# Moving two of the first conversions of the Chebyshev layer from VectorE to ScalarE

## What was changed

Slots 6 and 7 are converted by ScalarE instead of VectorE, and slot 8 by VectorE instead of ScalarE. ScalarE's order becomes `copy_xt(3)`, `convert(6)`, `copy_hi(3)`, `convert(7)`. VectorE does slots 8 and 10 there instead of 6, 7, 9 and 10, and slot 9 goes to ScalarE. On TensorE slot 5 comes ahead of `transposed(3)` instead of behind it, and slot 6 ahead of `top_product(3)`. The number of instructions stays the same, and `EARLY` is now the first slot of the regular loops of both engines.

```diff
--- before.py
+++ after.py
@@ -283,11 +283,11 @@
 
         NORM_AT = [READ_AT[m] + q for m, (g, q, c) in enumerate(CHUNKS) if GROUP_PASS[g] >= K - 2]
 
-        EARLY = 11
+        EARLY = 8
 
         def on_act(n):
 
-            return n in (0, 1, 2, 3, 4, 5, 8, 11, 13) if n < T // 2 else n % 16 in (1, 3, 5, 7, 9, 11, 13)
+            return n < EARLY or n % 16 in (1, 3, 5, 7, 9, 11, 13)
 
         def slot_rows(n):
 
@@ -665,8 +665,9 @@
             convert(5)
             copy_hi(2)
             copy_xt(3)
-            convert(8)
+            convert(6)
             copy_hi(3)
+            convert(7)
 
 
             def move_sums(m):
@@ -907,12 +908,13 @@
             transposed(2)
             use_slot(4)
             top_product(2)
+            use_slot(5)
             transposed(3)
-            use_slot(5)
+            use_slot(6)
             top_product(3)
 
 
-            for n in range(6, ALL_SLOTS + 8):
+            for n in range(7, ALL_SLOTS + 8):
                 if n < ALL_SLOTS:
                     use_slot(n)
                 for m in range(len(CHUNKS)):
@@ -1229,12 +1231,10 @@
             scale_x2(2)
             sum_squares(3)
             scale_x2(3)
-            convert(6)
-            convert(7)
+            convert(EARLY)
             low_part_of_top(2)
-            convert(9)
+            convert(EARLY + 2)
             low_part_of_top(3)
-            convert(10)
 
 
             def sums_of(c):
@@ -1322,7 +1322,7 @@
                             x3_chunk(m, part)
                         if p == K - 1 and 0 <= part < 7:
                             out_chunk(m, part)
-                if n < ALL_SLOTS and not on_act(n):
+                if n < ALL_SLOTS and not on_act(n) and n not in (EARLY, EARLY + 2):
                     convert(n)
 
 
```

## What the kernel has to compute

```python
def _L2_gnn_ref(x, L, weight):          # x: 4096 x 64, L: 4096 x 4096, weight: 4 x 64 x 64
    terms = [x, L @ x]
    for _ in range(2, K):               # K = 4
        terms.append(2.0 * (L @ terms[-1]) - terms[-2])
    feature = jnp.stack(terms, axis=0)
    return jnp.einsum('kni,kio->no', feature, weight)
...
x = _layernorm(x + _L0_gnn_ref(...), axis=-1)
x = _layernorm(x + _L1_gnn_ref(...), axis=-1)
x = _layernorm(x + _L2_gnn_ref(x, adj, L2_gnn_weight), axis=-1)
x = _layernorm(x + _L3_gnn_ref(0, x, adj), axis=-1)
```

## Where the time went without the edit

| what | value |
| --- | --- |
| median of 3 runs | 1120.91 us (1119.85 to 1121.24) |
| the profiled execution's own time | 1119.85 us |
| its span | 1118.1 us |
| busy: TensorE, VectorE, ScalarE | 838.7, 943.4, 906.5 us |
| conversions of slots on ScalarE (L637) | 114, mean 1910 ns |
| conversions of slots on VectorE (L1190) | 142, mean 1223 ns |
| granted clock 818 to 826 us | 0.50 |
| granted clock 828 to 838 us | 1.00 |
| TensorE busy from 836 to 1000 us | the whole time |
| TensorE busy from 1000 to 1100 us | 96.89 us |

### One profiled run, no edit

The page is one execution under the profiler, slowest core; times in us unless marked ns, Lnnn a source line. Parts: engine busy times, 40 slices in busy tenths (PEclk is TensorE's granted clock), DMA queues, the critical chain, the costliest instruction groups (busy, mean ns, idle before and its releaser), DMA issues.

```text
span 1118.1 us, 37721 instructions
## 1 busy us (share of the span) xinstructions
PE 838.7 (75%) x16966; PEld 763.0 (68%) x16966; DVE 943.4 (84%) x1050; ACT 906.5 (81%) x514; POOL 88.2 (8%) x270
## 2 busy tenths in 40 slices
PE   4877776566766666775767755767569999999996
PEld 4777775466766666775767755667558888887885
DVE  3564556799999999999999999999977776779898
ACT  3444434799999999999999998999958787887885
POOL 1443432000000000000000004010000000000000
PEclk7988988789798797888888877988879999999999
DMA  9999991400202002001010020010000000000001
GB/s 329 416 415 417 416 417 52 174 3 3 77 3 78 4 4 77 3 3 79 3 77 3 4 79 3 3 45 3 2 1 1 1 1 1 1 1 1 1 6 33
DMA packets 21745, 90.50 MB, mean 81 GB/s; under 512 B 11217, under 2 KB 11473, under 8 KB 12369
## 3 DMA queue, kind: packets, MB, share of 16 engines
q1 hardware_dynamic: 20688, 87.82, 19.8%
q10 hardware_dynamic: 896, 0.20, 0.1%
HBM read 85.79 MB, written 2.23 MB: 79 GB/s over the span
## 4 chain that ended last, share of the span: by engine, by line
DVE 30%; PE 25%; ACT 16%; issue 14%; DMA 13%; SPq 1%; DVEq 0%; ACTq 0%; POOL 0%; POOLq 0%
PE bank L863 17%; DMA big<-in_adj_dram 13%; ACT big L614 10%; DVE big L1086 9%; DVE big L1095 7%; ACT low L614 5%; PE bank L826 3%; DVE ring L1190 2%; DVE adj L936 2%; PE bank L877 2%; DVE low L1065 1%; DVE low L1086 1%; PE bank L874 1%; PE bank L834 1%; DVE low L1074 1%
## 5 line engine op out<-in xcount | busy, mean ns | idle before, releaser
L614 ACT ACTIVATE big<-big,low 128x4096 fp8e4<-128x4096 f32 x108 | 394.6, 3696 | 13.8 <-PE bank L826 11.6
L826 PE MATMUL bank<-low,big 128*128 128x54 bf16 x6656 | 243.7, 197 | 143.7 <-DVE big L1086 133.7
L826 PEld LDWEIGHTS bank<-low,big 128*128 128x128 fp8e4 x6656 | 222.7, 103 | 154.2 <-issue 153.2
L1086 DVE TENSOR_TENSOR big<-big,adj 128x1024 int32<-128x1024 int32 x208 | 254.1, 1245 | 6.7 <-ACT big L614 4.0
L863 PE MATMUL bank<-ring,rhs 128*128 128x512 f32 x1024 | 247.2, 396 | 4.9 <-DVE ring L1190 2.4
L637 ACT ACTIVATE ring<-adj 128x2048 fp32r<-128x2048 fp8e4 x114 | 212.9, 1910 | 34.1 <-PE bank L863 33.9
L1095 DVE TENSOR_SCALAR big<-big,low 128x4096 uint8<-128x4096 f32 x100 | 234.5, 2345 | 1.3 <-DVE low L1112 0.7
L863 PEld LDWEIGHTS bank<-ring,rhs 128*128 128x128 f32 x1024 | 189.3, 189 | 48.3 <-DVE ring L1190 6.5
L1190 DVE CAST ring<-adj 128x2048 fp32r<-128x2048 fp8e4 x142 | 171.2, 1223 | 37.5 <-PE bank L863 36.9
L614 ACT ACTIVATE low<-big,low 128x4096 fp8e4<-128x4096 f32 x48 | 177.3, 3693 | 0.0
L834 PE MATMUL bank<-low,adj 128*128 128x54 bf16 x4096 | 173.7, 198 | 2.8 <-issue 2.3
(11 more groups left out here) (140 smaller groups left out, 547.2 us busy)
## 6 DMA issues: line engine op xcount, KB each, us to landing
big<-in_adj_dram SPq DMA_DIRECT2D x64, 1024.0 KB, 12.7
big<-scratch_rows SPq DMA_DIRECT2D x7, 2048.0 KB, 8.3
big<-scratch_rows SPq DMA_DIRECT2D x3, 512.0 KB, 3.9
feat<-in_x_dram SPq DMA_DIRECT2D x2, 512.0 KB, 5.7
scratch_x<-big SPq DMA_DIRECT2D x4, 256.0 KB, 2.8
big<-scratch_x SPq DMA_DIRECT2D x1, 1024.0 KB, 5.8
out_dram<-feat SPq DMA_DIRECT2D x8, 128.0 KB, 2.0
low<-in_L_gnn_weight_dram SPq DMA_DIRECT2D x8, 16.0 KB, 2.5
```

The costliest lines, as they stand in the source:

```text
L614: nc.scalar.activation(mask[k % RING].bitcast(FP8), s_row[e], ACT.Sigmoid, bias=k_cur[:, k:k + 1], scale=STEP, saturate=False).then_inc(cm ...
L826: last = nc.tensor.matmul(bank[SUM_BANKS[e][it // PER_BANK]][:, c0:c0 + C3], m8[:, it * P:(it + 1) * P], g[:, jt, e, :, :].rearrange("p q ...
L1086: v.tensor_tensor(m32, m32, a32, ALU.bitwise_and).then_inc(mask_ready, 1)
```

## Timing with the edit

New time over old: 1.0083, so slower.

The changed kernel takes 1128.52 us (median of 4 runs, 1127.77 to 1130.58) beside 1120.58 us for the kernel before. The measured ratio is 1.0083, 95% interval 1.006 to 1.0106, which is +9.3 us on 1120.6 (6.7 to 11.9); the two medians alone are 7.9 us apart. Over all nine executions on record the changed kernel spread up to 1133.98 us. The profiled execution took 1128.42 us, with a span of 1126.6 us.

A forecast was written before the change was run, and what follows sets the result against it. It took TensorE's unbroken work from 835.9 us as the bound: two new 2.4 us waits ahead of it move block 7 from 837.1 to 842.6, +5.5 us, giving 1126.7 us, range 1124.8 to 1129.6.

The forecast's parts named there:

- what bounds the stretch: Third layer's start: from 835.9 us TensorE never pauses, 31 blocks in 28.39 us, so time lost ahead of it stays lost.
- the strongest way to no slowdown: Tail, 1000 to 1100 us: TensorE's 3.1 us idle absorbs the delay and only one new wait is real; 1121 us.
- the two waits: Ahead of blocks 6 and 7: TensorE waits 2.4 us each for ScalarE's copy and conversion; block 7 starts near 842.6.
- +5.5 us: Block 7 starts near 842.6 us instead of 837.1; no wait goes away in exchange.
- an extra risk: The two pauses at the third layer's start bring the clock down for two to three blocks; time near 1129 us.
- the conversions keep up later: Blocks 9, 11 and 13 on ScalarE: 1.81 us each against 1.82 for two TensorE blocks, so they should just keep up.

## Looking back

### Why the prediction had the right cause and too small a size

**The main cause.** Two round trips between TensorE and ScalarE were put in series onto the critical path at the start of the third layer, and each left TensorE idle for 2.48 us. Between the start of block (slot) 5 and the first `join`, at which the first 32 blocks are through, the changed kernel takes 39.07 us against 30.13: +8.94 us, the whole loss in the profiled executions (+9.3 us by the ratio of 1.0083, interval 6.7 to 11.9; the medians are 7.9 us apart). This stretch is meant below. About 6.0 us of it are the waits and the work moved onto the path, and 3.0 us are matmuls at half the clock behind the two pauses.

**Right: what bounds the stretch.** The prediction said that TensorE never pauses behind block 6, so that a delay there stays. The whole span grew by 8.5 us (1118.1 to 1126.6), which is the 8.94 us less the 0.45 us by which block 5 began sooner in that trace. Nothing was absorbed by the tail, which was named as the strongest way to no slowdown: from the first `join` to the end it was 253.95 us before and 253.96 us after.

**Right: the two waits.** The prediction said that conversions 6 and 7, now ScalarE's, would each stand behind a copy that waits for TensorE. Forecast were 2.4 us ahead of block 6 and 2.4 us ahead of block 7; both are 2.48 us. The transposition of the last row group moved behind block 5, the copy of its result comes after it, and conversion 6 stands behind that copy (0.60 + 1.81 us in the chain of waits). The product of the last group then waits for block 6, its copy for the product, and conversion 7 for that copy (again 0.60 + 1.81 us). A conversion needs nothing from these copies. It waits only because ScalarE takes its instructions in the written order. The Trainium skill, page "TensorE: Matmul & The Clock Gate", opening table, calls the queue of ScalarE strictly first in, first out. The traces agree: with each of the two conversions written ahead of its copy, conversion 6 started 0.32 us behind the start of block 5 instead of 2.17 us, ScalarE no longer idled between them, and the stretch was +2.34 us against before instead of +8.94.

**Right: both halves are needed.** TensorE's new order alone cost 0.96 us of the stretch (ratio 1.001), the conversions on ScalarE alone 2.30 us (ratio 1.0016), both together 8.94 us. The sum of the halves is 3.26; the other 5.7 us come from the combination, in which one engine's late product meets another engine's copy placed ahead of a conversion, and 2.96 of them are the clock (below). ScalarE's slower conversion (1.9 us against 1.2) is no explanation of the 8.94: with the load unchanged, TensorE's old order and ScalarE's conversions written first each gave back 6.6 us. The 2.3 us that stayed in both cases go with that load: there ScalarE worked without a gap, and TensorE's remaining pauses (1.72 and 1.03 us in all) were ended by its conversions.

**Wrong: the clock was left out of the sum.** The prediction added up the time at the full clock, +5.5 us, and kept the fall of the clock as an extra risk that would bring about 1129 us. That sum was near for what it counted: with 18 small matmul calls put into the two pauses the granted clock stayed at 1.00 and the stretch cost +5.98 us. It has a small slip: block 7 of the kernel before was put at 837.1 us, but one block of 0.91 us behind 835.91 is 836.8, so the prediction's own terms come to +5.8. The step that failed is the clock, put at nothing in the forecast. With each 2.48 us pause the granted clock fell to 0.50 (1.2 GHz): block 6 took 2.07 us instead of 1.20 and the product behind it 1.66 instead of 1.05, together 1.43 us later at block 7, and the blocks from 844 to 848 us lost another 1.53. The missing term is 2.96 us; 5.98 + 2.96 is the 8.94 measured. The trace of before had shown the price, in the first block of the layer, which took 2.07 us against 1.19 later; a long pause stood ahead of that layer's first work:

```profile
818.29 1.09 PE L710 MATMUL bank<-ident,feat 128*128 128x128 f32 x4 [13.24 <-DVE feat L1004]
```

The Trainium skill, same page, Part 1, says that "the default state is throttled, and activity releases the throttle". The traces agree with that in both directions: 0.50 from 818 to 826 us after a long pause, 1.00 from 828 us once the matmuls had gone on, and 0.50 again with each new pause.

**Too narrow: the range.** 1129.6 us as the upper end held the median of 1128.5 us but left no room above the risk's own 1129 us. Adding the +9.3 us of the measured ratio to 1120.6 gives 1129.9, beyond that end. With both waits and both falls in the sum (5.5 + 3.0) the middle belonged near 1129.4 us.

**Right: the conversions keep up later.** ScalarE's blocks 9, 11 and 13 need 1.81 us each for two blocks of TensorE at 1.82. With the pauses filled and the clock so held at 1.00, block 7 to the first `join` took 27.40 us against 27.33 before.

### What to carry to other kernels

When a producer is moved to another engine, look at what stands ahead of it in that engine's written order and what that in turn waits for: work that depends on nothing belongs ahead of work that waits for the engine it feeds. A wait newly put on the path of a busy TensorE is to be priced as the pause plus, where it brings the clock down, the slow matmuls behind it; here 4.96 us of pauses cost 2.96 us more. Pauses of 0.64 and 1.08 us, in the kernel with the conversions moved but TensorE's old order, left the clock at 1.00, and the whole stretch there was only 2.30 us longer. No run has a pause between 1.08 and 2.48 us on this path, and each kernel has one trace, so from which length on the clock falls, and whether it falls alike in every execution, is not shown.

### What the hardware showed that was not expected

The clock fell after each of two pauses of only 2.48 us, although it had stood at 1.00 when each of them began; the prediction had taken its price from a pause of 13 us. The first fall came inside the pause: at 837.5 us the clock was at 0.50, and the matmuls began again at 837.69. After the second, the window from 842 to 844 us still has 1.00 and that from 844 to 846 has 0.56, so the fall came when the matmuls had already begun again at 843.71. Pauses of 0.64 and 1.08 us, one block apart, left it at 1.00 throughout, and so did the 0.48 us that remained behind the filler.
